# New lists of work for the five engines of a gated linear attention and ternary MLP kernel

## The edit

Only the order of entries in the lists of the five engines changes: prologue, slot and epilogue of each. No entry is added or taken out over the whole run, and no entry's own code changes. An entry may move to another unit of a slot, with the prologue and the epilogue made to fit. The slots in full (SyncE's queue, GpSimd, ScalarE, VectorE, TensorE), and the start of TensorE's prologue; the other prologues and the epilogues are reordered in the same manner:

```diff
@@ -561,15 +561,15 @@
 
             def slot(b, u):
                 nxt, prev, after = unit_after(b, u, 1), unit_after(b, u, -1), unit_after(b, u, 2)
+                turn_decays(*after)
+                turn_keys(*unit_after(b, u, 3))
                 load(*unit_after(b, u, 6))
                 spread_totals(*unit_after(b, u, 3))
+                stack_keys(*unit_after(b, u, 3))
                 turn_z(*unit_after(b, u, 3))
                 turn_tokens(*unit_after(b, u, 5))
                 stack_queries(*unit_after(b, u, 4))
-                turn_keys(*unit_after(b, u, 4))
-                turn_decays(*unit_after(b, u, 3))
                 store(b, u)
-                stack_keys(*unit_after(b, u, 4))
...
@@ -777,20 +774,20 @@
 
             def slot(b, u):
                 nxt, prev, after = unit_after(b, u, 1), unit_after(b, u, -1), unit_after(b, u, 2)
-                attn_low(*nxt, 0)
+                attn_high(*nxt, 0)
+                attn_low(b, u, 1)
+                weigh_values(*after, 0)
                 diagonal_state(*nxt, 1)
-                weigh_values(*after, 0)
+                split_decay(*after)
                 residual(b, u)
+                attn_high(*nxt, 1)
                 normalise(*unit_after(b, u, 5), 0)
                 weigh_values(*after, 1)
                 normalise(*unit_after(b, u, 5), 1)
+                attn_low(*nxt, 0)
+                xt_low(*unit_after(b, u, 5))
                 diagonal_state(*after, 0)
-                xt_low(*unit_after(b, u, 5))
                 sums_before(*unit_after(b, u, 3))
-                attn_high(*nxt, 1)
-                split_decay(*unit_after(b, u, 3))
-                attn_high(*after, 0)
-                attn_low(*nxt, 1)
...
@@ -1166,32 +1162,32 @@
 
             def slot(b, u):
                 nxt, prev, after = unit_after(b, u, 1), unit_after(b, u, -1), unit_after(b, u, 2)
-                squares_high(*nxt, 0)
+                values_gates(*unit_after(b, u, 3), 1)
+                rectified(*nxt, 3)
                 gate_exp(*unit_after(b, u, 3))
-                squares(*nxt, 0)
                 gate_log(*unit_after(b, u, 3))
-                rstd_guess(*unit_after(b, u, 5))
-                squares_high(*nxt, 1)
-                squares(*nxt, 1)
                 log_high(*unit_after(b, u, 3))
-                rectified(*nxt, 2)
-                decay_transposed(*after)
-                squares(*nxt, 2)
-                rectified(*nxt, 3)
-                squares_high(*nxt, 2)
+                squares_high(*nxt, 3)
                 rectified(*after, 0)
+                squares(*nxt, 3)
+                rectified(*after, 1)
                 xt_high(*unit_after(b, u, 5))
                 queries_high(*unit_after(b, u, 4))
+                z_high(*unit_after(b, u, 3))
+                decay_transposed(*after)
+                squares_high(*after, 0)
+                squares_high(*after, 1)
+                squares(*after, 0)
+                rectified(*after, 2)
                 queries_full(*unit_after(b, u, 4))
-                squares_high(*nxt, 3)
+                squares(*after, 1)
+                squares(*after, 2)
+                values_gates(*unit_after(b, u, 4), 0)
+                decay_exp(*unit_after(b, u, 3))
                 keys_high(*unit_after(b, u, 4))
+                squares_high(*after, 2)
+                rstd_guess(*unit_after(b, u, 6))
                 keys(*unit_after(b, u, 4))
-                decay_exp(*unit_after(b, u, 3))
-                squares(*nxt, 3)
-                values_gates(*unit_after(b, u, 4), 0)
-                values_gates(*unit_after(b, u, 4), 1)
-                rectified(*after, 1)
-                z_high(*unit_after(b, u, 4))
...
@@ -1906,245 +1901,241 @@
 
             def slot(b, u):
                 nxt, prev, after = unit_after(b, u, 1), unit_after(b, u, -1), unit_after(b, u, 2)
+                scale_y(b, u)
+                mask(*after, 0, 0)
+                mask(*after, 0, 1)
+                keys_low(*unit_after(b, u, 3))
+                mask(*after, 0, 2)
                 dens(*unit_after(b, u, 3))
-                scalars_of(*unit_after(b, u, 5))
+                refine_rstd(*unit_after(b, u, 5))
                 chunk_out(*nxt, 1)
+                log_low(*unit_after(b, u, 3))
+                mask(*after, 0, 3)
                 mask(*after, 1, 0)
+                sums_taken(*unit_after(b, u, 3))
                 mask(*after, 1, 1)
-                squares_low(*nxt, 0)
-                log_low(*unit_after(b, u, 3))
-                squares_low(*nxt, 1)
-                scale_y(b, u)
+                squares_low(*nxt, 2)
+                mask(*after, 1, 2)
+                mask(*after, 1, 3)
+                carry_state(*after, 0)
+                chunk_out(*after, 0)
+                stats_of(*unit_after(b, u, 6))
                 z_low(*unit_after(b, u, 3))
-                carry_state(*after, 0)
-                mask(*after, 1, 2)
-                refine_rstd(*unit_after(b, u, 5))
-                chunk_out(*after, 0)
-                sums_taken(*unit_after(b, u, 3))
-                mask(*after, 1, 3)
-                mask(*unit_after(b, u, 3), 0, 0)
-                stats_of(*unit_after(b, u, 6))
+                squares_low(*nxt, 3)
+                squares_low(*after, 0)
+                clip_log(*unit_after(b, u, 3))
                 queries_low(*unit_after(b, u, 4))
-                carry_state(*after, 1)
-                clip_log(*unit_after(b, u, 3))
-                squares_low(*nxt, 2)
-                write_factors(*unit_after(b, u, 3))
-                mask(*unit_after(b, u, 3), 0, 1)
                 waits_for_stats(*unit_after(b, u, 6))
                 moments_of(*unit_after(b, u, 6))
-                keys_low(*unit_after(b, u, 4))
-                mask(*unit_after(b, u, 3), 0, 2)
-                squares_low(*nxt, 3)
-                mask(*unit_after(b, u, 3), 0, 3)
+                carry_state(*after, 1)
+                scalars_of(*unit_after(b, u, 6))
+                squares_low(*after, 1)
+                write_factors(*unit_after(b, u, 3))
...
@@ -2471,34 +2462,34 @@
 
             def slot(b, u):
                 nxt, prev, after = unit_after(b, u, 1), unit_after(b, u, -1), unit_after(b, u, 2)
-                projected(b, u, 3)
                 attn_projected(b, u)
+                scores(*after, 0, 0)
+                hidden(*after, 0)
+                scores(*after, 0, 1)
+                values_gates(*unit_after(b, u, 3), 1)
+                scores(*after, 0, 2)
+                projected(*nxt, 0)
+                projected(*nxt, 1)
+                hidden(*after, 1)
+                scores(*after, 0, 3)
+                scores(*after, 1, 0)
+                queries_t(*unit_after(b, u, 4))
+                scores(*after, 1, 1)
+                cumulate(*unit_after(b, u, 3))
                 state_update(*after, 0)
                 values(*after, 0)
                 scores(*after, 1, 2)
+                scores(*after, 1, 3)
+                hidden(*after, 2)
                 carried(*after, 0)
-                cumulate(*unit_after(b, u, 3))
-                queries_t(*unit_after(b, u, 4))
-                scores(*after, 1, 3)
-                hidden(*after, 0)
-                projected(*nxt, 0)
-                scores(*unit_after(b, u, 3), 0, 0)
+                projected(*nxt, 2)
+                hidden(*after, 3)
                 state_update(*after, 1)
                 values(*after, 1)
                 carried(*after, 1)
                 keys(*unit_after(b, u, 4))
-                scores(*unit_after(b, u, 3), 0, 1)
-                hidden(*after, 1)
+                projected(*nxt, 3)
                 values_gates(*unit_after(b, u, 4), 0)
-                projected(*nxt, 1)
-                scores(*unit_after(b, u, 3), 0, 2)
-                values_gates(*unit_after(b, u, 4), 1)
-                scores(*unit_after(b, u, 3), 0, 3)
-                projected(*nxt, 2)
-                hidden(*after, 2)
-                hidden(*after, 3)
-                scores(*unit_after(b, u, 3), 1, 0)
-                scores(*unit_after(b, u, 3), 1, 1)
...
@@ -2507,168 +2498,161 @@
                 group_sums()
+                rank_products()
+                keys(0, 0)
                 queries_t(0, 0)
-                keys(0, 0)
-                rank_products()
                 values_gates(0, 0, 0)
+                reach_row()
                 values_gates(0, 0, 1)
-                reach_row()
+                fc_weights(0)
                 rank_weights(0)
+                rank_weights(1)
                 queries_t(0, 1)
-                rank_weights(1)
-                cumulate(0, 0)
-                fc_weights(0)
                 fc_weights(1)
                 fc_weights(2)
+                fc_weights(3)
+                cumulate(0, 0)
                 keys(0, 1)
...
```

(289 more changed lines are left out.)

426 lines of the change are left out of this document (170 added, 256 removed).

## The computation

```python
def _L0_attn_ref(x, Wq, Wk, Wv, Wo, gw, sw):
    ...
    KV = jnp.einsum('blhd,blhe->blhde', K, V)
    g = jax.nn.sigmoid(x.reshape(B, L, H, d) @ gw.T)
    g = jnp.clip(g, 1e-06, None)
    log_c = jnp.clip(jnp.cumsum(jnp.log(g), axis=1), -30.0, 30.0)
    Gc = (jnp.exp(log_c) + 1e-06)[..., None]
    R = jax.nn.silu(K @ sw.T)[..., None]
    S = jnp.cumsum(KV * R / Gc, axis=1) * Gc
    out = jnp.einsum('blhd,blhde->blhe', Q, S).reshape(B, L, D)
    return out @ Wo.T

def _L0_ffn_ref(x, fast_b, w_fc, w_proj, u, v, gate):
    ...
    h = _bitlinear(x, w_fc) + gate * (x @ v.T @ fast_b.T @ u.T)
    r = jnp.maximum(h, 0.0)
    return _bitlinear(r * r, w_proj)
x = L0_attn_x
xn = _layernorm(x, axis=-1)
x = x + _L0_attn_ref(xn, ...) + _L0_ffn_ref(xn, ...)
```

## The kernel as it stood

| | before |
|---|---|
| median of the runs | 664.02 us |
| the profiled execution | 665.62 us, span 663.8 us |
| TensorE matmul (PE) busy | 627.0 us (94%) |
| VectorE (DVE) busy | 482.3 us (73%) |
| ScalarE (ACT) busy | 438.8 us (66%) |
| GpSimd (POOL) busy | 372.9 us (56%) |
| mean granted TensorE clock | 0.985 of full speed |
| TensorE's share of the chain that ended last | 81% |

### Profiler output for the unedited kernel

One profiled execution on the slowest core, in us unless ns is written; L12 is line 12 of the kernel. 1 busy time (PEld: TensorE's weight loads), 2 busy tenths in 40 slices (PEclk: granted clock), 3 DMA queues, 4 the chain that ended last, 5 costly groups with the idle time before them and its releaser, 6 DMA issues.

```text
span 663.8 us, 21434 instructions
## 1 busy us (share of the span) xinstructions
PE 627.0 (94%) x7674; PEld 538.8 (81%) x7674; DVE 482.3 (73%) x1270; ACT 438.8 (66%) x1036; POOL 372.9 (56%) x506
## 2 busy tenths in 40 slices
PE   4789989989999999999999999999999999999996
PEld 3577878878888888888888888888887888878875
DVE  6668867877767777877776777777677777766772
ACT  3566766666666767667667676676676667656553
POOL 4797745645565455455654554566545355653462
PEclk9769999999999999999999999999999999999999
DMA  9346477675766777555676566556667655554510
GB/s 313 91 99 99 99 114 169 125 145 121 115 118 137 131 135 145 130 130 112 131 135 135 133 142 125 130 112 133 135 132 133 135 129 120 111 120 102 118 50 32
DMA packets 190345, 83.30 MB, mean 125 GB/s; under 512 B 121872, under 2 KB 189712, under 8 KB 190240
## 3 DMA queue, kind: packets, MB, share of 16 engines
q1 hardware_dynamic: 188000, 79.32, 57.1%
q10 hardware_dynamic: 2240, 2.62, 1.2%
HBM read 12.43 MB, written 8.39 MB: 31 GB/s over the span
## 4 chain that ended last, share of the span: by engine, by line
PE 81%; DVE 4%; issue 4%; SPq 4%; POOL 3%; DMA 3%; ACT 1%; POOLq 0%; ACTq 0%; DVEq 0%
PE y_bank L2454 14%; PE hid_a L2433 8%; PE attn_bank L2398 8%; PE hid_b L2433 7%; PE front_b L2335 6%; PE y_bank L2468 6%; PE front_b L2294 6%; PE front_a L2316 5%; PE score_a L2364 4%; PE attn_bank L2412 4%; PE score_b L2364 4%; PE attn_bank L2383 3%; PE hid_a L2435 2%; PE hid_b L2435 2%; SPq L481 2%
## 5 line engine op out<-in xcount | busy, mean ns | idle before, releaser
L1844 DVE TENSOR_TENSOR masked<-score_a,shapes_sb 128x512 f32<-128x512 f32 x128 | 87.8, 686 | 62.6 <-PE score_a L2364 62.5
L2454 PE MATMUL y_bank<-wproj_t,sq_h 128*128 128x256 f16 x512 | 118.4, 273 | 0.8 <-DVE y_both L1903 0.8
L2454 PE MATMUL y_bank<-wproj_t,sq_l 128*128 128x256 f16 x512 | 118.4, 273 | 0.0
L775 POOL TENSOR_TENSOR y_both<-y_both,x_sb 128x512 f32<-128x512 f32 x32 | 40.9, 1278 | 135.4 <-DVE y_both L1903 135.4
L1891 DVE TENSOR_TENSOR sq_l<-relu_sq,sq_h 128x512 f16<-128x512 f32 x128 | 90.6, 710 | 3.9 <-ACT relu_sq L1165 3.6
L1844 DVE TENSOR_TENSOR masked<-score_b,shapes_sb 128x512 f32<-128x512 f32 x128 | 87.1, 680 | 1.7 <-PE score_b L2364 1.7
L1165 ACT ACTIVATE relu_sq<-relu_sq 128x512 f32<-128x512 f32 x128 | 79.1, 621 | 2.0 <-DVE sq_l L1891 2.0
L1156 ACT ACTIVATE sq_h<-relu_sq 128x512 f16<-128x512 f32 x128 | 79.9, 625 | 0.3 <-issue 0.2
L1129 ACT ACTIVATE decay_t<-turned_halves 128x1024 uint16<-128x1024 uint16 x32 | 44.0, 1374 | 45.1 <-DMA turned_halves<-decay_halves 45.1
L2433 PE MATMUL hid_a<-xt,wfc_t 128*128 128x256 f16 x512 | 73.3, 273 | 0.0
L2433 PE MATMUL hid_b<-xt,wfc_t 128*128 128x256 f16 x512 | 73.3, 273 | 0.0
(11 more groups left out here) (209 smaller groups left out, 1607.6 us busy)
## 6 DMA issues: line engine op xcount, KB each, us to landing
q_diag<-q SPq DMA_DIRECT2D x256, 64.0 KB, 2.7
k_stack<-k SPq DMA_DIRECT2D x128, 128.0 KB, 3.6
x_sb<-in_x SPq DMA_DIRECT2D x32, 256.0 KB, 3.8
out_y<-y_both SPq DMA_DIRECT2D x32, 256.0 KB, 2.7
relu_sq<-in_w_fc ACTq DMA_DIRECT2D x1, 1024.0 KB, 11.1
pj_nat<-in_w_proj ACTq DMA_DIRECT2D x1, 1024.0 KB, 13.7
y_both<-in_w_qk ACTq DMA_DIRECT2D x1, 512.0 KB, 4.7
w_stage<-in_w_qkvz_t SPq DMA_DIRECT2D x1, 512.0 KB, 6.3
```

What stands on the lines that cost most here:

```text
L1844: nc.vector.tensor_tensor(masked[:, c, g].rearrange("p (h n) -> p h n", h=4), score_bank[g % 2][:].rearrange("p (h n) -> p h n", h=4), cau ...
L2454: last = mm(y_bank[:, c * D:(c + 1) * D], part[:, q, at:at + P], wproj_t[:, 2 * q + i], start=(q == i == c == n == 0), stop=False, skip_gr ...
```

## Measured

Faster: a run takes 2.5% less time than it did.

The kernel after takes 648.68 us (median of four runs, 647.38 to 650.23), where the kernel before took 665.17 us in the runs beside it. The ratio is 0.9749, with a 95% interval of 0.9709 to 0.9789: faster by 2.5%, or 16.5 us. The forecast was 658.5 us, range 650 to 667.

What follows compares the result with a forecast made beforehand. The prediction took TensorE to bound the kernel where the lists repeat, with only its idle time able to move: 664 us, less 7 for waits of the score matmuls, plus 1 for the start, given as 658.5 us, range 650 to 667.

Steps and rivals of the forecast that it cites:

- the 627 us of busy time: TensorE's busy time over the whole kernel, claimed to stay because no matmul is added or removed.
- the unnamed waits: Score matmuls' waits on TensorE whose releaser the trace does not name: 10.2 us in 13 waits, the longest 1.49 us.
- about 6 us of slack: Room claimed between stacking the keys in one round and taking a unit's first scores second in the next.
- 0.5 to 1 us of slack on VectorE: Claimed for masks, halves of the squares and state each, within the round, so TensorE should stay fed.
- The way to the slower side: VectorE misses its slack by 0.4 us in 27 rounds, or the start loses alike: about 672 us; slower by over 0.5%: 0.17.
- 13.8 us of listed waits: Score matmuls' waits on TensorE, 10.2 us unnamed and 3.6 us for VectorE's mask; 6 to 8 us expected to go.
- 100 quiet us: The stretch from 200 to 300 us, where TensorE is busy 99.09 of 100 us at the full granted clock.
- the reordered start: Weights' preparation reordered on all engines; TensorE idles 9.5 us in the first 20 us, 5.9 in the next; 1 us added.

## Review

### Why the prediction was too cautious

**The main cause.** The kernel before let the first scores of a unit stand so close behind the transfers that bring its keys that TensorE waited for their landing in 17 of 32 units; the new lists put 3 to 5 us between the two. With only this wait taken away from the old lists (the scores read the keys of the unit before, which have long landed), the kernel took 656.29 us instead of 666.17 (1.6% of the measured 2.5%). With the fourth score group also taken 0.87 us later, so that it waits less for its mask, it took 651.86 us (2.1%). And in the new kernel, moving the first scores 4.5 us earlier brought the waits back and 648.68 us became 657.06; 1.85 us earlier still gave 709.15.

**Right: TensorE bounds the rounds, and no work goes.** The prediction said that no matmul is added or removed and only idle time can move. The weight loads number 7674 in both kernels, and an undisturbed round (the work of TensorE's list for one unit) takes 18.68 us before and 18.69 after. But the prediction also let the 627 us of busy time stay, and they fell to 622.0 with the same matmuls (622.2 in the old lists with both waits gone): not only idle time moved.

**Right: what the unnamed waits are, and that VectorE keeps up.** The prediction read them as waits for the stacked keys, from the code of the first score group, and the landing 0.09 us before each of them confirms it, as does the run without this wait. It gave the new order about 6 us of slack; it has 3.2 to 5.4, and that was enough. It gave the masks 0.5 to 1 us of slack on VectorE and said that TensorE would stay fed; the waits for the mask are 1.7 us in the whole kernel after. The way to the slower side, 0.4 us missed in every round, did not come.

**Wrong: how much of the waits would go.** This is the step that failed. The prediction took 13.8 us of listed waits (10.2 for the keys, 3.6 for the mask), expected 6 to 8 of them to go and put 7 us into its sum, without a reason for the half that should stay. By the places of the lists nothing kept them: the keys have slack in every round, not in half. Of the 13.8 us, 1.7 were left. In the old lists, the time that the prediction put at 7 us came to 9.9 us with the wait for the keys alone taken away and to 14.3 us with the fourth group moved as well. (The sum as written, 664 - 7 + 1, is 658.0 and not 658.5 us, which changes nothing here.)

**Wrong: the size of the waits.** The list of waits itself was too short. It counts the time in which no matmul is shown as busy, and a float16 matmul of 256 columns is shown for 0.273 us while the next undisturbed one starts 0.109 us after it. The last two ahead of the longest wait of the kernel before:

```profile
588.36 0.27 PE L2454 MATMUL y_bank<-wproj_t,sq_h 128*128 128x256 f16 x1
588.46 0.27 PE L2454 MATMUL y_bank<-wproj_t,sq_l 128*128 128x256 f16 x1
```

So each wait is listed 0.16 us short, and four, of 0.06 to 0.17 us, are not listed at all. The longest is listed with 1.49 us; the last matmul ahead of it started at 588.46 us and the scores at 590.23, 1.77 us apart where 0.109 is normal, so TensorE lost 1.66 us. Counted by starts, the waits of first scores in the kernel before are 12.7 us and not 10.2. The missing 0.16 us stands in the busy row instead, which is one reason why that row shrank when the waits went. The prediction also read the busy row from 100 quiet us, with 0.91 us idle; from 200 to 600 us 6.0 us were idle, and 8.0 were lost when each matmul is counted at its undisturbed spacing and the rest of the time as lost.

The Trainium skill ("Perfetto Trace Analysis", section "Identifying the Most-Contended Engine") warns of just this: matmul busy time is no good measure of the distance to the limit, and the busy time of the weight loads is better. The traces agree: between 80 and 600 us the matmul row was at 97.7% before and grew by 2.2%, while the busy time of the weight loads grew by 3.3%, from 438.02 to 452.53 us.

**Wrong: the start.** The prediction added 1 us for the reordered start. By 80 us the new kernel is 1.7 us ahead by that count. The next 120 us, half of them still under the prologue's lists, give 6.2 us, and those are largely the same waits for keys: the first five units that waited so, up to 190 us, lost 5.0 us to them.

**What stays open.** Between the old lists with both waits gone (ratio 0.9794) and the new kernel (0.9749) lie about 3 us. The intervals of the two overlap, so this rest is not clear of noise. The traces put 1.5 us of it ahead of 80 us and the rest mostly between there and 200 us; no run isolated it. Nor did a run isolate the start's lists from the rest. And of the 4.4 us that the later fourth group gained, its waits explain a part: 3.4 of the 5.3 us between the two traces.

### What to carry to other kernels

Where fixed lists feed a busy engine, look at each entry that waits for a transfer and read from the trace how long before it the transfer lands: 0.1 us means that it waits, and a few us of slack are worth an entry's new place. The Trainium skill ("DMA: Bandwidth & Descriptors", section "Rules for kernel authors") says it as a rule, to issue a transfer early and wait on its semaphore late. Here the waiting end was what moved: counted from the start of a unit's key projection, the transfers are issued after 11.0 us before the change and 12.9 behind it, and the first scores start after 17.0 us before the change and 23.3 behind it (medians of units 6 to 30). The same transfers of 5 to 7 us became free. Move the consumer's followers with it: the first scores moved later, with the rest of VectorE's old list kept, turned the waits for keys into 17.2 us of waits for masks, and the kernel took 674.22 us. And measure an engine's stalls by the starts of its instructions against their normal spacing, not by its busy row.

### What was not expected of the hardware

The time at half the TensorE clock shrank with the new start. In the first 20 us the granted clock was 1.00 in both kernels, with TensorE busy for 10.51 us before and 12.81 after; then it fell. From 20 to 45 us it was 0.66 before and 0.86 after, a mix of its two levels (1.2 and 2.4 GHz), which makes 17 us (2 x 0.34 x 25) at the lower level before and 7 us (2 x 0.14 x 25) after:

```profile
20.00:45.00 25.00, 19.07 (x122) 14.77 (x121) 14.63 (x49) 14.23 (x36) 23.29 (x23) 0.66 0.38 88
```

```profile
20.00:45.00 25.00, 18.69 (x150) 15.19 (x149) 17.87 (x58) 16.95 (x43) 24.92 (x24) 0.86 0.33 82
```

The kernel before was the extreme: the four other traces with the old start show 0.73 to 0.80 in this stretch, and the two others with the new start 0.86.

Yet only 1.7 us came of it by 80 us. A likely reason, which no run isolated, is that GpSimd is busy for nearly all of that stretch in both kernels (23.29 and 24.92 of 25 us), and TensorE waits there for what it prepares: 2.6 and 1.7 us before, 3.6 us after.
